# A transformer block on eight cores: the end of its attention rearranged (head 12's projections, x1's first tile, the down products)

## The chip, the cores and the metric

The kernel runs on one Trainium2 chip, as one program on all 8 NeuronCores, with no exchange between them. The time is the device time of the slowest core in microseconds. TensorE (PE) multiplies into PSUM, VectorE (DVE) and ScalarE (ACT) empty PSUM, GpSimd (POOL) works on SBUF, SyncE (SP) issues the transfers. PEld is TensorE's loading of weights.

## The reference

One block over x of 2 x 1024 x 512 in float32, layer norms without gains:

```python
x = x + layernorm(attn(layernorm(x), W_Q, W_K, W_V, W_O))   # 16 heads of 128, causal
x = x + layernorm(ffn(layernorm(x), w1, w3, w2))
# attn: softmax(q k^T / sqrt(128)) v, then sum over heads of z W_O
# ffn:  w1, w3, w2 made ternary (-s, 0, s; s = mean |w|); silu(h w1) * (h w3), then w2; hidden 1365
```

## The kernel before, in words

Each core owns 256 query rows of one of the two sequences, in two tiles of 128 (every fourth row, so causal work is even), and computes the keys and values of its whole sequence itself. A value that enters a product in full precision is split into a high and a low part; a product is then three (high by high, high by low, low by high: `TERMS`). ScalarE writes the high part ("hi", a copy out of PSUM) and VectorE the low one ("lo", PSUM less the high part). Weights are split by ScalarE and POOL.

The order of the work is written out by hand. `steps(h)` lists TensorE's steps of head `h`, `vector_steps(h)` and `scalar_steps(h)` those of VectorE and ScalarE; POOL follows the weight steps of `scalar_steps`. The steps are: S scores (tile 0 in one bank, tile 1 in two), T the transposes of the probabilities (three groups), K, Q and V the keys, queries and values of coming heads, Z the product of the probabilities with the values, Y their product with the input rows (for the second half of the keys, a pair of heads at a time), W what turns Y into values (`project_weighed`, in the last pair `project_last`), O the output projection of a head and tile (`output`, L1205, three products of 512 columns), after which VectorE adds the scaled result to `acc` (L949). "o" is the split of a head's output weights (L632 on ScalarE, L555 on POOL; `load_o` on SP waits for POOL's result of the head before). P packs probabilities on VectorE (L898).

Banks set who waits. O of head 12 goes to `tp[0]` and `tp[1]`, which T of head 14 uses next; O of head 13 goes to `accum[2]` and `tp[1]`, and T1 of head 15 needs `tp[1]` back:

```python
elif h == LAST and part == 1:
    pe.wait_ge(s_acc_free, done(("O", h - 2, 1)))
```

At the end of head 15 comes x1, the rows after attention (`x1_of`: sum L799, statistics L791 and L793; POOL makes the reciprocal root, L594 and L600; `x1_norm` L807). `x1_transpose` (L1214) turns it into one bank, `x1_hi` (L648) and `x1_lo` (L812) split it, and the feed-forward stage begins: `up` (L1293, six pieces, each w1 and w3), `silu` (L726), `gated` (L971), `g_transpose` (L1307), `down` (L1319). Before, `up` waits once for the low half of a whole tile of x1. VectorE also cuts w2 to ternary here (L831, L833), in the order of `FFN_EVACUATIONS`, and the third group of down products of a tile waits for the last cut. w2 is loaded a second time for it, by SP, once Q of head 15 is done. `FFN_STEPS` is TensorE's order in this stage.

Of the kernel before, what the change touches and what calls it, by code (L numbers as in the profile page):

```python
# [16 lines left out]
ALU = mybir.AluOpType  # L17
# [5 lines left out]
P = 128  # L23
# [51 lines left out]

def steps(h):
# [13 lines left out]
    if h % 2 == 0:  # L90
# [3 lines left out]
    return ahead + [y[0], y[1], *mean, ("Z", h, 0), y[2], y[3], ("half V", pair + 1, 1), ("W", h - 1, 0), ("V", pair + 1, 1),  # L94
                           ("W", h, 0), ("O", h - 1, 0), ("O", h - 1, 1)] + ([("O", h, 0), ("O", h, 1)] if h < LAST - 2 else [])


def vector_steps(h):
# [15 lines left out]
    return order + [y[0], *mean, *y[1:], ("W", h - 1, 0), ("V", h // 2 + 1, 1), ("W", h, 0), ("O", h - 1, 0), ("O", h - 1, 1)  # L114
                           ] + ([("O", h, 0)] if h < LAST - 2 else [])


def scalar_steps(h):
# [14 lines left out]
    order += [*y, ("W", h - 1, 0), ("V", h // 2 + 1, 1), ("W", h, 0)]  # L133
# [8 lines left out]
def is_use(op):  # L142
# [10 lines left out]

RING = [op for op in PE_ORDER if op[0] in ("Q", "V") or op[0] == "K" and op[2] == 0 and op[1]
# [10 lines left out]
             ("g", 3), ("down", 0), ("down", 1), ("g", 4), ("down", 2), ("g", 5), ("down", 3), ("down", 4), ("down", 5))  # L165
# [12 lines left out]
def block_kernel(nc, x, xq, mask_in, wkqo, wv, w1, w3, w2, out):  # L178
    ctx = ExitStack()
    with ctx:  # L180
# [85 lines left out]
        rowsum, rowsum1, rinv = few(3), few(1), few(2 * QT)  # L266
# [48 lines left out]
        def bank(op):  # L315
# [9 lines left out]
            if n < HEADS - 2 and op not in (("O", LAST - 2, 0), ("O", LAST - 2, 1)):  # L325
# [3 lines left out]
            if kind == "O":  # L329
                return tp[1] if part and n != LAST - 1 else accum[2]  # L330
# [65 lines left out]
        def y_places(op):  # L396

            y, sums = y_rows[:, op[2]], bank(op).rearrange("p (b l q) -> p b l q", b=2, l=2)
            return y[:, :, 0, :], y[:, :, 1, :], sums[:, 0], sums[:, 1]

# [213 lines left out]
        def _(act):  # L614
# [135 lines left out]
        def _(dve):  # L750
# [44 lines left out]
            def x1_of(t):  # L795
# [4 lines left out]
                                               ALU.mult, ALU.add).then_inc(s_x1_sum, 1)  # L800
                dve.wait_ge(s_x1_sum, t + 1)
                statistics(1, t, x1_shifted[:, t, :])

            def x1_norm(t):
                n = 2 + t
                dve.wait_ge(s_lrstd[1], t + 1)
                nc.vector.tensor_scalar(x1n[:, t, :], x1_shifted[:, t, :], l_mv[:, 2 * n:2 * n + 1], l_rstd[:, n:n + 1],  # L807
                                        ALU.subtract, ALU.mult).then_inc(s_x1n, 1)

            def x1_lo(t):  # L810
                dve.wait_ge(s_x1hi, t + 1)
                nc.vector.tensor_tensor(x1nt[:, 1, :, q_tile(t)], tp[t][:, :].rearrange("p (c q) -> p c q", c=C),  # L812
                                        f32(x1nt[:, 0, :, q_tile(t)]), ALU.subtract).then_inc(s_x1lo, 1)
# [66 lines left out]
            for h in range(HEADS):  # L880
                sums, cuts = ABS_COUNT.get(h, 0), ternary_pieces(h)
                for op in vector_steps(h):
# [17 lines left out]
                    elif op[0] == "T":  # L900
                        n, r = 3 * h + op[2], QT * (h % 2)
# [18 lines left out]
                    elif op[0] == "x1":  # L920
                        x1_of(0)
                    elif op[0] == "x1n":
# [16 lines left out]
                    elif op[0] == "O":  # L939
                        t, r = op[2], QT * (op[1] % 2) + op[2]  # L940
# [53 lines left out]
            x1_of(1)  # L994
            x1_norm(1)
# [18 lines left out]
        def _(pe):  # L1014
# [170 lines left out]
            def output(op):  # L1185
# [6 lines left out]
                elif op == ("O", LAST - 2, 0):  # L1192
                    pe.wait_ge(s_acc_free, done(("W", LAST - 2, 0)))
                elif op == ("O", LAST - 2, 1):
                    pe.wait_ge(s_t_free, 3 * (LAST - 1) + 2)
                elif op == ("O", LAST - 1, 0):
                    pe.wait_ge(s_acc_free, done(("O", LAST - 2, 0)))
                elif op == ("O", LAST, 0):
                    pe.wait_ge(s_acc_free, done(("O", LAST - 1, 0)))
                elif op == ("O", LAST - 1, 1):  # L1200
                    pe.wait_ge(s_acc_free, done(("O", LAST, 0)))
# [7 lines left out]
            def x1_transpose(t):  # L1209
                pe.wait_ge(s_x1n, t + 1)  # L1210
# [178 lines left out]
```

## Time and profile before

| | |
|---|---|
| time, three runs | 366.12, 366.15, 366.26 us (median 366.15) |
| profiled execution | 366.05 us |
| span of its slowest core | 364.2 us (all cores 360.1 to 364.2) |
| PE busy | 351.4 us, 96% of the span, 2112 products |
| DVE, ACT, POOL busy | 264.3, 158.3, 93.5 us |
| PE in the chain that ended last | 87% |

A span runs from a core's first to its last instruction; the execution is longer than that by what lies around it. The clock is the share of TensorE's full speed that was granted. A row of a timeline merges neighbours of one form: "x6" is six instructions, and the number in brackets is the engine's idle time before them with what ended it. Ends of products are modelled; the start of the next row tells the pace.

### The profile page before, as it was taken

Reading aid. Unit: us, or ns where it says so; the run is one execution under the profiler, and the core shown is the slowest. Engines: PE = TensorE matmul, PEld = TensorE weight load, DVE = VectorE, ACT = ScalarE, POOL = GpSimd, SP = SyncE. Lnnn points to the kernel's source line nnn. Section 1 sums busy time; section 2 is a strip of 40 time slices with the busy share of each in tenths; the row PEclk is TensorE's granted clock in tenths of the full one; section 3 lists DMA queues with packets and bytes.
Section 4 is the critical chain, followed back from the end, with each engine's and each line's share of the span. In section 5 each row is a group of like instructions: output and inputs, shape, how many; then the busy total and the mean of one; then the engine's idle time right before and its main releaser. Section 6 shows DMA issues by size and latency. Waiting matters only on the chain.

```text
span 364.2 us, 5504 instructions; the slowest of 8 cores (360.1 to 364.2 us)
## 1 busy us (share of the span) xinstructions
PE 351.4 (96%) x2112; PEld 311.5 (86%) x2112; DVE 264.3 (73%) x563; ACT 158.3 (43%) x332; POOL 93.5 (26%) x83
## 2 busy tenths in 40 slices
PE   7899999999999999999999999999999998989993
PEld 7878889888989898989898988898899877958872
DVE  5875495979674859564888698868885856678874
ACT  1475563437254624462356236533644244123320
POOL 3362840233024212412241224032404011011001
PEclk9999999999999999999999999999999998789998
DMA  7993292131383111202211211130113027000001
GB/s 193 329 325 113 90 326 79 58 88 30 99 336 88 29 58 59 84 10 82 58 44 46 86 49 44 53 88 1 31 58 88 0 70 278 1 2 0 0 2 58
DMA packets 9098, 32.14 MB, mean 88 GB/s; under 512 B 1136, under 2 KB 1264, under 8 KB 8304
## 3 DMA queue, kind: packets, MB, share of 16 engines
q1 hardware_dynamic: 9072, 31.79, 27.8%
q8 instruction: 17, 0.28, 0.3%
q14 instruction: 9, 0.07, 0.1%
HBM read 31.26 MB, written 0.52 MB: 87 GB/s over the span
## 4 chain that ended last, share of the span: by engine, by line
PE 87%; DVE 7%; DMA 1%; ACT 1%; POOL 1%; issue 1%; SPq 0%; POOLq 0%; DVEq 0%
PE score L1043 12%; PE accum L1043 12%; PE accum L1073 11%; PE score L1095 8%; PE accum L1055 6%; PE tp L1155 6%; PE score L1293 4%; PE tp L1113 4%; PE accum L1205 3%; PE tp L1156 3%; PE tp L1205 3%; PE accum L1319 2%; PE accum L1135 2%; PE score L1135 2%; PE accum L1180 1%; DMA ternary_f<-x 1%
## 5 line engine op out<-in xcount | busy, mean ns | idle before, releaser
L555 POOL TENSOR_TENSOR w_kqo<-raw_kqo,w_kqo 128x512 fp32r<-128x512 f32 x16 | 20.7, 1292 | 131.2 <-ACT w_kqo L632 131.2
L691 ACT ACTIVATE probs<-score,small 128x512 f32<-128x512 f32 x48 | 32.8, 686 | 49.6 <-DVE small L886 34.5
L1073 PE MATMUL accum<-w_v,tokens 128*128 128x256 f32 x384 | 50.7, 286 | 0.0
L1043 PE MATMUL score<-tokens,w_kqo 128*128 128x512 f32 x192 | 48.0, 398 | 0.0
L1073 PEld LDWEIGHTS accum<-w_v,tokens 128*128 128x128 f32 x384 | 47.3, 191 | 0.2 <-issue 0.2
L1043 PE MATMUL accum<-tokens,w_kqo 128*128 128x512 f32 x192 | 46.3, 390 | 0.0
L1043 PEld LDWEIGHTS accum<-tokens,w_kqo 128*128 128x128 f32 x192 | 36.0, 188 | 7.6 <-DVE w_kqo L772 0.2
L1043 PEld LDWEIGHTS score<-tokens,w_kqo 128*128 128x128 f32 x192 | 34.9, 188 | 6.8
L545 POOL TENSOR_TENSOR w_kqo<-raw_kqo,w_kqo 128x1024 fp32r<-128x1024 f32 x14 | 33.6, 2399 | 13.9 <-ACT w_kqo L628 13.9
L1095 PE MATMUL score<-keys,qt 128*128 128x512 f32 x144 | 35.9, 392 | 0.3 <-DVE qt L784 0.2
L1155 PE MATMUL tp<-by_rows 128*128 128x512 f32 (+1 forms) x116 | 32.6, 346 | 0.0
L565 POOL TENSOR_TENSOR w_v<-raw_v,w_v 128x1024 fp32r<-128x1024 f32 x7 | 16.8, 2404 | 61.3 <-ACT w_v L639 61.3
L1095 PEld LDWEIGHTS score<-keys,qt 128*128 128x128 f32 x144 | 26.4, 188 | 6.3 <-DVE qt L784 0.7
L1156 PE MATMUL tp<-by_rows 128*128 128x256 f32 (+1 forms) x116 | 27.3, 253 | 0.0
L1055 PE MATMUL accum<-tokens,w_kqo 128*128 128x256 f32 x192 | 26.8, 288 | 0.1
L787 DVE TENSOR_TENSOR keys<-score,keys 128x512 fp32r<-128x512 f32 x16 | 11.1, 691 | 20.8 <-ACT keys L644 20.8
L904 DVE TENSOR_TENSOR by_rows<-tp,by_rows 128x512 fp32r<-128x512 f32 x32 | 22.0, 687 | 4.8 <-ACT by_rows L697 4.8
L1055 PEld LDWEIGHTS accum<-tokens,w_kqo 128*128 128x128 f32 x192 | 23.9, 189 | 0.5 <-issue 0.5
L706 ACT ACTIVATE y_rows<-tp 128x256 fp32r<-128x256 f32 x29 | 11.2, 386 | 29.3 <-PE tp L1156 29.3
L1155 PEld LDWEIGHTS tp<-by_rows 128*128 128x128 f32 x116 | 22.4, 193 | 1.6
L787 DVE TENSOR_TENSOR values<-accum,values 128x512 fp32r<-128x512 f32 x16 | 10.9, 689 | 17.3 <-ACT values L644 17.3
L1156 PEld LDWEIGHTS tp<-by_rows 128*128 128x128 f32 x116 | 22.6, 195 | 0.4
(158 smaller groups left out, 710.8 us busy)
## 6 DMA issues: line engine op xcount, KB each, us to landing
raw_kqo<-wkqo SPq DMA_DIRECT2D x14, 512.0 KB, 3.6
ternary_f<-w SPq DMA_DIRECT2D x2, 2816.0 KB, 10.5
raw_kqo<-wkqo SPq DMA_DIRECT2D x18, 256.0 KB, 2.7
raw_v<-wv SPq DMA_DIRECT2D x7, 512.0 KB, 3.5
ternary_f<-x SPq DMA_DIRECT2D x8, 256.0 KB, 6.4
ternary_f<-w SPq DMA_DIRECT2D x1, 1536.0 KB, 7.9
tokens_f<-w SPq DMA_DIRECT2D x1, 1536.0 KB, 7.3
ternary_f<-w SPq DMA_DIRECT2D x1, 1280.0 KB, 7.9
```

The source lines that it names most:

```text
L545: nc.gpsimd.tensor_tensor(w_kqo[:, n % 2, 1, 0:2 * D], raw_kq(n), f32(w_kqo[:, n % 2, 0, 0:2 * D]), ALU.subtract).then_inc(s_kq, 1)
L555: nc.gpsimd.tensor_tensor(w_kqo[:, n % 2, 1, 2 * D:3 * D], raw_kqo[:, 2 * D:3 * D], f32(w_kqo[:, n % 2, 0, 2 * D:3 * D]), ALU.subtract).th ...
L691: nc.scalar.activation(probs[:, PLACES[n]:PLACES[n] + HALF], score[n][:, :], ACT.Exp, bias=negmax[:, t:t + 1], scale=1.0 if n == 1 else -1 ...
L787: nc.vector.tensor_tensor(lo, src, f32(hi), ALU.subtract).then_inc(s_acc_free, 1)
L904: nc.vector.tensor_tensor(lo, t_bank(op[2]), f32(hi), ALU.subtract).then_inc(s_t_free, 1)
L1043: ins = nc.tensor.matmul(bank(op)[:, :], w_kqo[:, head % 2, a, c * E:(c + 1) * E], xnt[:, b, c, half_of(half)], start=(c == 0 and n == 0), ...
L1055: ins = nc.tensor.matmul(dst, w_kqo[:, head % 2, a, D + c * E:D + (c + 1) * E], own[:, b, c, :, 0:OWN], start=(c == 0 and n == 0), stop=(c ...
L1073: ins = nc.tensor.matmul(bank(op)[:, k * 2 * E:(k + 1) * 2 * E], xnt[:, a, c, q_tile(2 * part + k)], w_v[:, pair % 2, b, c * 2 * E:(c + 1) ...
L1095: ins = nc.tensor.matmul(score[tile + half][:, :], qt[:, a, q_tile(tile)], kt[:, b, half_of(half)], start=(n == 0), stop=(n == 2))
L1155: nc.tensor.matmul(sums[:, :, first:P], x_rows[:, 0, j, q_tile(c)], p[:, :, q], start=(j == 0), stop=False)
L1156: ins = nc.tensor.matmul(sums[:, 0:2, first:P], x_rows[:, 1, j, q_tile(c)], p[:, 0:2, q], start=False, stop=(j == HK - 1))
L1205: ins = nc.tensor.matmul(bank(op)[:, :], zt[:, h % 2, a, z_tile(t)], w_kqo[:, (h + 1) % 2, b, 2 * D:3 * D], start=(n == 0), stop=(n == 2))
```

## The change

Nine things, in the order of the diff. (1) At the end of head 13, W of head 13 goes ahead of the second half of V, on all engines (`in_turn`). (2) O of head 12 leaves the end of head 13 and is done first thing in head 15. (3) O of head 13, both tiles, follows head 15's scores; on VectorE it stands between the last score reduction and P. (4) The split of head 14's output weights moves from head 14 to head 15, after the first exponential. (5) The held projections take `tp[0]`, `tp[1]` and, one after the other, `accum[2]` (`HELD`); T0 and T1 of head 15 wait for the first tiles of heads 12 and 13. (6) Reciprocals of row sums are kept for four heads instead of two. (7) x1's first tile is normalised, turned and split in two halves of 256 columns, into `tp[0]` and `score[2]`; its statistics (`x1_statistics`, taken out of `x1_of`) come after the last Y split on VectorE; `x1_norm`, `x1_transpose`, `x1_hi` and `x1_lo` all go part by part, as `x1_hi` below. (8) `up` takes the high part of a half, then its low part, with a wait for each. (9) The last transposes of g go ahead of the third group of down products. The diff takes away no product; the words "no products of nothing there" answer to no line of it.

```diff
+def in_turn(h, values, weighed):
+    return [values, weighed] if h < LAST - 2 else [weighed, values]
 def steps(h):
     if h == LAST:
-        return [("O", h - 2, 0), s[0], s[1], ("O", h - 2, 1), ("Z", h - 1, 0), ("Z", h - 1, 1), t[0], t[1], t[2],
+        return [("O", h - 3, 0), ("O", h - 3, 1), s[0], s[1], ("O", h - 2, 0), ("O", h - 2, 1), ("Z", h - 1, 0), ("Z", h - 1, 1), t[0], t[1], t[2],
...
-    return ahead + [y[0], y[1], *mean, ("Z", h, 0), y[2], y[3], ("half V", pair + 1, 1), ("W", h - 1, 0), ("V", pair + 1, 1),
-                           ("W", h, 0), ("O", h - 1, 0), ("O", h - 1, 1)] + ([("O", h, 0), ("O", h, 1)] if h < LAST - 2 else [])
+    return ahead + [y[0], y[1], *mean, ("Z", h, 0), y[2], y[3], ("half V", pair + 1, 1), ("W", h - 1, 0),
+                    *in_turn(h, ("V", pair + 1, 1), ("W", h, 0))] + ([("O", n, t) for n in (h - 1, h) for t in range(QT)] if h < LAST - 2 else [])
 def vector_steps(h):
     if h == LAST:
-        return [("O", h - 2, 0), *s, ("O", h - 2, 1), ("Z", h - 1, 0), t[0], t[1], t[2], ("O", h - 1, 0),
-                ("Z", h, 0), y[0], ("O", h, 0), y[1], y[2], ("x1", h, 0), y[3], ("x1n", h, 0), ("W", h - 1, 1), ("W", h, 1),
+        return [("O", h - 3, 0), ("O", h - 3, 1), *s[:3], ("O", h - 2, 0), ("O", h - 2, 1), s[3], ("Z", h - 1, 0), t[0], t[1], t[2], ("O", h - 1, 0),
+                ("Z", h, 0), y[0], ("O", h, 0), y[1], y[2], ("x1", h, 0), y[3], ("x1s", h, 0), ("W", h - 1, 1), ("x1n", h, 0), ("W", h, 1),
                 ("O", h - 1, 1), ("X", h, 0), ("O", h, 1)]
 def scalar_steps(h):
     if h == LAST:
-        return [*s, ("Z", h - 1, 0), t[0], t[1], t[2], ("o", h + 1, 0), ("Z", h, 0), *y, ("W", h - 1, 1), ("W", h, 1),
+        return [s[0], ("o", h, 0), s[1], ("Z", h - 1, 0), t[0], t[1], t[2], ("o", h + 1, 0), ("Z", h, 0), *y, ("W", h - 1, 1), ("W", h, 1),
     if h == HEADS - 2:
-        return [s[0], ("o", h + 1, 0), s[1], ("K", h + 1, 0), t[0], ("K", h + 1, 1), t[1], t[2], ("Q", h + 1, 0)]
+        return [*s, ("K", h + 1, 0), t[0], ("K", h + 1, 1), t[1], t[2], ("Q", h + 1, 0)]
+HELD = [op for op in PE_ORDER if op[0] == "O" and op[1] >= LAST - 3 and op not in (
+    ("O", LAST - 3, 0), ("O", LAST - 2, 0), ("O", LAST, 1))]
...
-             ("g", 3), ("down", 0), ("down", 1), ("g", 4), ("down", 2), ("g", 5), ("down", 3), ("down", 4), ("down", 5))
+             ("g", 3), ("down", 0), ("down", 1), ("g", 4), ("g", 5), ("down", 2), ("down", 3), ("down", 4), ("down", 5))
-        rowsum, rowsum1, rinv = few(3), few(1), few(2 * QT)
+        rowsum, rowsum1, rinv = few(3), few(1), few(4 * QT)
+            if kind == "O" and n >= LAST - 3:
+                return {(LAST - 3, 0): tp[0], (LAST - 2, 0): tp[1], (LAST, 1): tp[1]}.get((n, part), accum[2])
+        def x1_parts(t):
+            if t == 0:
+                return (slice(0, 2), tp[0], 1), (slice(2, C), score[2], 2)
+            return (slice(0, C), tp[1], 3),
             def x1_hi(t):
-                act.wait_ge(s_x1t, t + 1)
-                nc.scalar.activation(x1nt[:, 0, :, q_tile(t)], tp[t][:, :].rearrange("p (c q) -> p c q", c=C), ACT.Copy
-                                     ).then_inc(s_x1hi, 1)
+                for chunks, bank_of, n in x1_parts(t):
+                    act.wait_ge(s_x1t, n)
+                    nc.scalar.activation(x1nt[:, 0, chunks, q_tile(t)], by_chunk(bank_of, chunks), ACT.Copy).then_inc(s_x1hi, 1)
...
             def transpose_probs(h, part):
-                if part < 2 and h and h % 2 == 0:
+                if part < 2 and 0 < h < LAST - 1 and h % 2 == 0:
                     pe.wait_ge(s_acc_free, done(("O", h - 2, part)))
-                elif h == LAST and part == 1:
-                    pe.wait_ge(s_acc_free, done(("O", h - 2, 1)))
+                elif h == LAST and part < 2:
+                    pe.wait_ge(s_acc_free, done(("O", LAST - 3 + part, 0)))
             def output(op):
+                elif h >= LAST - 3:
+                    if op in (("O", LAST - 3, 0), ("O", LAST - 2, 0)):
+                        pe.wait_ge(s_t_free, 3 * (LAST - 1) + 1 + h - (LAST - 3))
+                    elif op != ("O", LAST, 1):
+                        at = HELD.index(op)
+                        pe.wait_ge(s_acc_free, done(HELD[at - 1] if at else ("W", LAST - 3, 0)))
             def up(i):
-                pe.wait_ge(s_x1lo, t + 1)
                 for w in range(2):
-                    for c in range(C):
-                        for b in range(2):
+                    for chunks, _, n in x1_parts(t):
+                        for b in range(2):
+                            pe.wait_ge((s_x1hi, s_x1lo)[b], n)
+                            for c in range(chunks.start, chunks.stop):
                                 first = w * MC * D + c * MC * P
...
```

## Rows read from the trace of the kernel before

**Rows 1.** the cores: span and mean granted clock.
```profile
...
core 2: 362.1 us, clock 0.988
```
**Rows 2.** TensorE's timeline, core 3, heads 13 to 15: start us, us, engine, line, form.
```profile
...
286.48 1.60 PE L1205 MATMUL tp<-w_kqo,zt 128*128 128x512 f32 x6
287.93 2.21 PE L1095 MATMUL score<-keys,qt 128*128 128x512 f32 x9
...
297.90 0.85 PE L1205 MATMUL accum<-w_kqo,zt 128*128 128x512 f32 x3
299.00 1.20 PE L1095 MATMUL score<-keys,qt 128*128 128x512 f32 x4 [0.24 <-DVE qt L784]
```
**Rows 3.** TensorE's timeline, core 3, head 15 and feed-forward.
```profile
...
303.63 0.62 PE L1113 MATMUL tp<-identity,probs 128*128 128x128 f32 x4
305.14 0.66 PE L1113 MATMUL tp<-identity,probs 128*128 128x128 f32 x4 [0.89 <-DVE acc L949]
...
306.30 0.35 PE L1135 MATMUL accum<-by_rows,values 128*128 128x256 f32 x1 [0.40 <-DVE by_rows L904]
...
312.51 1.63 PE L1205 MATMUL accum<-w_kqo,zt 128*128 128x512 f32 x3
...
324.70 5.73 PE L1293 MATMUL score<-ternary,tokens 128*128 128x512 f32 x24
...
351.64 1.63 PE L1319 MATMUL accum<-tokens,by_rows 128*128 128x512 f32 x6 [0.30 <-DVE tokens L833]
```
**Rows 4.** TensorE's timeline, core 4, head 15.
```profile
...
305.67 0.36 PE L1135 MATMUL accum<-by_rows,values 128*128 128x256 f32 x1 [0.40 <-DVE by_rows L904]
...
316.63 0.39 PE L1167 MATMUL accum<-y_rows,w_v 128*128 128x256 f32 x1 [1.45 <-DVE y_rows L844]
...
320.44 5.75 PE L1293 MATMUL score<-ternary,tokens 128*128 128x512 f32 x24 [0.72 <-DVE tokens L812]
```
**Rows 5.** TensorE's timeline, core 0, head 15.
```profile
...
306.14 0.36 PE L1135 MATMUL accum<-by_rows,values 128*128 128x256 f32 x1 [0.40 <-DVE by_rows L904]
...
321.51 6.03 PE L1293 MATMUL score<-ternary,tokens 128*128 128x512 f32 x24
```
**Rows 6.** stretches, first core 3, then core 4: us, PE busy, clock, DMA, GB/s.
```profile
...
309.30:312.50 3.20, 3.20 (x12) 0.50 0.00 0
321.00:324.70 3.70, 3.57 (x11) 0.54 0.00 0
...
309.30:312.50 3.20, 3.20 (x24) 1.00 0.00 0
```
**Rows 7.** ScalarE's timeline, core 3, head 15.
```profile
...
304.28 0.60 ACT L697 ACTIVATE by_rows<-tp 128x512 fp32r<-128x512 f32 x1 [0.28 <-PE tp L1113]
```
**Rows 8.** VectorE's timeline, core 3, head 15.
```profile
...
303.87 0.56 DVE L898 TENSOR_TENSOR probs<-probs 128x384 f32<-128x384 f32 x1 [1.51 <-ACT probs L691]
...
305.52 0.68 DVE L904 TENSOR_TENSOR by_rows<-tp,by_rows 128x512 fp32r<-128x512 f32 x1
...
307.27 1.21 DVE L910 TENSOR_TENSOR small<-small 128x1 f32<-128x1 f32 x1
```
**Rows 9.** GpSimd's timeline, core 3, head 15.
```profile
...
307.20 1.27 POOL L555 TENSOR_TENSOR w_kqo<-raw_kqo,w_kqo 128x512 fp32r<-128x512 f32 x1 [14.53 <-ACT w_kqo L632]
```
**Rows 10.** VectorE's timeline, core 4, x1's first tile.
```profile
...
314.89 0.69 DVE L791 BATCH_NORM_STATS2 small<-values_f 128x6 f32<-128x512 f32 x1
...
315.72 0.39 DVE L842 TENSOR_TENSOR rest<-score,y_rows 128x256 f32<-128x256 f32 x1
...
316.81 0.55 DVE L807 TENSOR_SCALAR values_f<-values_f,small 128x512 f32<-128x512 f32 x1 [0.23 <-POOL small L600]
...
319.69 0.69 DVE L812 TENSOR_TENSOR tokens<-tp,tokens 128x512 fp32r<-128x512 f32 x1 [0.32 <-ACT tokens L648]
```
**Rows 11.** DMA issues of core 3, at 292.7 and 298.5: KB, us to landing.
```profile
...
raw_kqo<-wkqo SPq DMA_DIRECT2D x1, 256.0 KB, 2.6
...
tokens_f<-w SPq DMA_DIRECT2D x1, 1280.0 KB, 10.1
```

More of the change, by code:

```diff
@@ L132, in scalar_steps @@
         return order + ([("nat", 0, n) for n in range(HK)] if h == 0 else []) + [("V", h // 2 + 1, 0)]
[L133 removed]
+    order += [*y, ("W", h - 1, 0), *in_turn(h, ("V", h // 2 + 1, 1), ("W", h, 0))]
     return order + ([("v", (h + 3) // 2, 0)] if (h + 3) // 2 < PAIRS else [])
@@ L324, in bank @@
                 return (tp[1], score[1], score[2], score[0])[part] if n == PAIRS - 1 else tp[part % 2]
-            if n < HEADS - 2 and op not in (("O", LAST - 2, 0), ("O", LAST - 2, 1)):
+            if kind == "O" and n >= LAST - 3:
+                return {(LAST - 3, 0): tp[0], (LAST - 2, 0): tp[1], (LAST, 1): tp[1]}.get((n, part), accum[2])
+            if n < HEADS - 2:
                 if kind == "O":
@@ L328, in bank @@
                 return accum[2] if n % 2 == 0 else score[1]
-            if kind == "O":
-                return tp[1] if part and n != LAST - 1 else accum[2]
             if part == 0:
@@ L806, in x1_norm @@
                 dve.wait_ge(s_lrstd[1], t + 1)
-                nc.vector.tensor_scalar(x1n[:, t, :], x1_shifted[:, t, :], l_mv[:, 2 * n:2 * n + 1], l_rstd[:, n:n + 1],
-                                        ALU.subtract, ALU.mult).then_inc(s_x1n, 1)
+                for chunks, _, _ in x1_parts(t):
+                    cols = slice(chunks.start * P, chunks.stop * P)
+                    nc.vector.tensor_scalar(x1n[:, t, cols], x1_shifted[:, t, cols], l_mv[:, 2 * n:2 * n + 1],
+                                            l_rstd[:, n:n + 1], ALU.subtract, ALU.mult).then_inc(s_x1n, 1)
             def x1_lo(t):
-                dve.wait_ge(s_x1hi, t + 1)
-                nc.vector.tensor_tensor(x1nt[:, 1, :, q_tile(t)], tp[t][:, :].rearrange("p (c q) -> p c q", c=C),
-                                        f32(x1nt[:, 0, :, q_tile(t)]), ALU.subtract).then_inc(s_x1lo, 1)
+                for chunks, bank_of, n in x1_parts(t):
+                    dve.wait_ge(s_x1hi, n)
+                    nc.vector.tensor_tensor(x1nt[:, 1, chunks, q_tile(t)], by_chunk(bank_of, chunks),
+                                            f32(x1nt[:, 0, chunks, q_tile(t)]), ALU.subtract).then_inc(s_x1lo, 1)
             abs_done, rests = [0], [0]
@@ L1209, in x1_transpose @@
             def x1_transpose(t):
-                pe.wait_ge(s_x1n, t + 1)
                 pe.wait_ge(s_acc_free, done(("Z", LAST, 0) if t == 0 else ("O", LAST, 1)))
-                for c in range(C):
-                    ins = nc.tensor.transpose(tp[t][:, c * P:(c + 1) * P], x1n[:, t, c * P:(c + 1) * P], identity[:, :])
-                ins.then_inc(s_x1t, 1)
+                for chunks, bank_of, n in x1_parts(t):
+                    pe.wait_ge(s_x1n, n)
+                    for at, c in enumerate(range(chunks.start, chunks.stop)):
+                        ins = nc.tensor.transpose(bank_of[:, at * P:(at + 1) * P], x1n[:, t, c * P:(c + 1) * P],
+                                                  identity[:, :])
+                    ins.then_inc(s_x1t, 1)
             def keep_busy(count):
@@ L1289, in up @@
                 for w in range(2):
-                    for c in range(C):
+                    for chunks, _, n in x1_parts(t):
                         for b in range(2):
-                            first = w * MC * D + c * MC * P
-                            ins = nc.tensor.matmul(up_bank(i, w), x1nt[:, b, c, q_tile(t)],
-                                                   tern_f32r[:, first + cols.start:first + cols.stop],
-                                                   start=(c == 0 and b == 0), stop=(c == C - 1 and b == 1))
+                            pe.wait_ge((s_x1hi, s_x1lo)[b], n)
+                            for c in range(chunks.start, chunks.stop):
+                                first = w * MC * D + c * MC * P
+                                ins = nc.tensor.matmul(up_bank(i, w), x1nt[:, b, c, q_tile(t)],
+                                                       tern_f32r[:, first + cols.start:first + cols.stop],
+                                                       start=(c == 0 and b == 0), stop=(c == C - 1 and b == 1))
                 ins.then_inc(s_up, 1)
```

28 lines of the change are left out of this document (13 added, 15 removed).

## The prediction

> **What bounds the kernel now.** I read the views in this order. The spans and clocks of the cores say which core counts: the time is that of the slowest core, core 3, with a span of 364.2 us in an execution of 366.05, so 1.85 us lie around it. The median of the three runs shown is 366.15; sums below go against 366.05, and 0.10 is added at the end. Core 2 ends at 362.1 [rows 1].
>
> TensorE's timeline then shows that TensorE is the bound and where it is not full. Through heads 13 and 14 one product follows another, so what leaves TensorE there is won in full [rows 2]. In the last head it waits: 0.89 us ahead of T1, its second group of transposed probabilities, for an `acc` addition on VectorE, then 0.40 for T0's low half ahead of the first product with the values, which I call Z from here [rows 3]. Later it waits 1.45 for the last of the `y_rows` splits and 0.72 for x1's low half ahead of the first up product (core 4, [rows 4]), and 0.30 for the last cut of w2 ahead of the third down product [rows 3].
>
> The clock is the larger part. From Z to the first up product core 4 needs 14.77 us (305.67 to 320.44), core 0 needs 15.37 (306.14 to 321.51), core 3 needs 18.40 (306.30 to 324.70) [rows 3 to 5]. The work is the same. The granted clock tells why: core 3 has 0.50 from 309.3 to 312.5, the lower of the two levels, 1.2 against 2.4 GHz, where core 4 has 1.00, and 0.54 again from 321.0 to 324.7 [rows 6]. Core 0 pays for one fall, late, 0.60; core 3 pays 3.63 for two, so its first one costs 3.03. Ahead of that first fall TensorE did nine transposes and two waits between 303.63 and 306.30, 2.67 us, and core 4 did the same and kept its clock: the waits are just long enough to lose it on some cores.
>
> **The change, part by part.** *Head 12's projections leave the end of head 13.* Two groups of three products go: 286.48 to 287.93, 1.45 us [rows 2]. W of head 13 goes ahead of the second half of V; both are the same products in another order. W's split must be done before the second score tile of head 14 writes its bank; V's second half (twelve products of half the width of those six, so also about 1.45) and the first score tile now lie between, longer than one copy and two additions over 256 columns (0.4 each by 0.39 in [rows 10]). I take the whole 1.45; without that cover up to 0.6 of it would be lost.
>
> *They come back at the head of head 15.* Six products stand where three did. They began at 297.90, so the scores begin at 299.35 instead of 299.00: the three already covered most of the wait for Q's split. T0 came 4.63 after the scores (303.63 less 299.00). It now has three more products ahead of it, half of 1.45, so it begins at 299.35 + 4.63 + 0.73 = 304.71. T1 no longer waits for an addition, since its bank is freed early in the head. The two additions of head 13, about 0.7 each (0.68 for 512 columns [rows 8]), go where VectorE waited 1.51 for the exponentials [rows 8], so they are covered by that wait and no more than just. Z then waits for T0 alone: 0.65 to ScalarE's copy (303.63 to 304.28 [rows 7]), 0.60 for the copy and a step of 0.03, and 0.78 from VectorE's low half to Z (305.52 to 306.30 [rows 3, 8]). That is 306.77 against 306.30, 0.47 later. Both parts together: -1.45 + 0.47 = -0.98. The wait of 0.89 goes, but what is late next is T0's low half, with one wait of about 1.1 us. If VectorE is late for it, as it was before (305.52, though the copy was there at 304.9), up to 0.6 is lost.
>
> *Head 14's output weights move.* Their copy, POOL's subtraction and the load behind them move from head 14 into head 15, after the first exponential. On SP the load of head 15's output weights is queued behind POOL's result, and behind that load stands the second load of w2. The copy ends at the latest when VectorE's wait of 1.51 begins (303.87 + 0.35 - 1.51 = 302.71), POOL adds 1.27 [rows 9], so the load is issued at about 304.1. It lands in 2.6 when alone [rows 11], and with a copy of 0.60 and POOL's 1.27 the weights are there at about 308.6; the projection that needs them began at 312.51 on core 3 and would now at 312.98 [rows 3]. w2 is cut only after the first gate, some 15 us later. Cost nothing, with the bound from above in the rivals.
>
> *x1's first tile.* VectorE's statistics over x1 (314.89 to 315.72, 0.83 on core 4) go behind the last `y_rows` split, so that split and the last products of W come 0.83 sooner and the wait of 1.45 shrinks to 0.62 [rows 4, 10]. Normalising waits for the statistics and is 0.83 later: 317.64 instead of 316.81. From there to x1's low half VectorE took 2.88, with 0.32 idle [rows 10]; one split of W, about 0.5 (two additions, each half as wide as that of 0.39), now stands ahead of it, so the first low half begins near 317.64 + 2.88 - 0.32 - 0.5 = 319.7. With 0.42 for half of it the low products begin at 320.1, and two high products, about 0.5, run before. That is as if the stage began at 319.6 instead of 320.44: -0.8. Bounds: +0.2, if the halves' added steps (two copies, two subtractions, two normalisations in place of one each) eat it and a copy more; -1.3 if the products of the high halves cover more.
>
> *Down products.* The last three transposes go ahead of the third group and fill the wait of 0.30; four of this kind take about 0.45 (305.14 and 0.66 with its pipelined end), three some 0.3. I take -0.25, bounds 0 and -0.30. VectorE sets that wait; its own idle time in front of gates lets it follow the earlier start. The added waits on TensorE ask for halves whose writers run in the same order; queued behind each is the whole stage, which waited for all of x1 before. The diff takes away no product: nothing for that. More columns for the reciprocals cost nothing either.
>
> Sum without the clock: -0.98 - 0.8 - 0.25 = -2.03.
>
> *The clock.* The second fall came with a wait of 1.45 and one of 0.72; of these 0.62 and a shorter one stay, and I take the fall as gone: -0.60. The first: from T0 to Z it was 2.67 us, now 306.77 - 304.71 = 2.06, again nine transposes and a single wait, with the same small products behind. Two of eight cores lost their clock there, and one is enough. No row shows a stretch in between; I take it to stay, since 2.06 is nearer to 2.67 than to the stretches without a wait. Bounds: 0 and -3.03.
>
> 366.05 - 2.03 - 0.60 + 0.10 = 363.5.
>
> **The rivals.** *The first fall goes too.* For it: the stretch is shorter and core 4 kept its clock even through the longer one. Against it: one core of eight is enough. Then core 2 is the slowest: 362.1 - 2.63 + 1.85 + 0.10 = 361.4.
>
> *Head 15's output weights come late, slower than before.* Place: the projection that began at 312.51. Price: a load behind others took 10.1 [rows 11]; with that, weights at 304.1 + 10.1 + 1.9 = 316.1, a stall of 3.1, and an empty TensorE loses the clock once more, 3.03: 363.5 + 6.1 = 369.6. It decides from a landing of about 7 us on. Against it: the load is issued ahead of w2's, not behind.
>
> *POOL holds VectorE.* A sum over one element per lane took 1.21, from 307.27, while POOL's subtraction ran from 307.20 for 1.27 [rows 8, 9]. The same subtraction for head 14 now ends near 304.1 and the packing of probabilities on VectorE, two operands out of SBUF, begins near 304.2. If POOL is a little later the packing waits up to 1.27: 364.8. The Trainium skill (SBUF — State Buffer, "Who interferes with whom") has it that a VectorE instruction with two inputs from SBUF contends with GpSimd reading SBUF; by that rule, with which the sum of 1.21 agrees, the packing would wait and the additions out of PSUM would not.
>
> *The halves don't do what they say:* x1's part gives nothing, 364.3.
>
> **How the numbers follow.** Forecast 363.5 with 0.54; first fall gone 361.4 with 0.25; packing held 364.8 with 0.07; halves without effect 364.3 with 0.08; late weights 369.6 with 0.06. The range runs from the second case, with half a microsecond for its terms, to the packing case: 360.9 to 365.1. About 0.73 us, 0.2%, is what a measurement of this kernel can tell from no change: faster is below 365.4, slower above 366.9. Faster 0.89, since all but the last case lie there, less 0.05 for terms that are off together; same 0.04; slower 0.07.
>
> **What would show it.** Right: six products ahead of head 15's scores and no wait ahead of T1; one wait of about 1.1 ahead of Z; the wait for the last `y_rows` split near 0.6; the first up products ahead of the low half; no 0.30 ahead of the third down group. The clock at 0.50 behind Z on at least one core, and at 1.00 ahead of the up products. Wrong: no core with a low clock there (361.4), a wait ahead of Z over 1.6, a wait of head 15's projection for POOL, or a wait ahead of T1 for the packing.

## The result: 1.5% faster, and 2.4 us faster than forecast

Time after: 361.11 us (359.90 to 361.22, four runs) against 366.20 of the kernel before (366.12 to 367.01), ratio 0.985 [0.982, 0.987]. The forecast was 363.5: a gain of 2.7 where 5.1 came. The profiled execution took 361.18 with a span of 359.4. Slow executions, in which two or more cores of a die had a mean clock of 0.94 or less, are left out of every median and count below, 8 of 62 of the kernel before.

The cores of after answer [rows 1]; those not shown have 356.9 to 358.0.

```profile
core 2: 359.4 us, clock 0.994
...
core 4: 357.7 us, clock 0.996
```

TensorE's timeline, core 2, the slowest of after, heads 13 to 15 and feed-forward (start us, us, engine, line, form), answering [rows 2 to 5]:

```profile
285.24 1.65 PE L1099 MATMUL accum<-w_v,tokens 128*128 128x256 f32 x12
286.73 2.23 PE L1121 MATMUL score<-keys,qt 128*128 128x512 f32 x9
...
296.72 0.86 PE L1228 MATMUL tp<-w_kqo,zt 128*128 128x512 f32 x3
297.42 0.85 PE L1228 MATMUL accum<-w_kqo,zt 128*128 128x512 f32 x3
298.11 2.22 PE L1121 MATMUL score<-keys,qt 128*128 128x512 f32 x9
...
303.29 1.05 PE L1139 MATMUL tp<-identity,probs 128*128 128x128 f32 x8
...
305.37 0.35 PE L1161 MATMUL accum<-by_rows,values 128*128 128x256 f32 x1 [0.91 <-issue]
...
306.25 0.22 PE L1162 MATMUL accum<-by_rows,values 128*128 128x128 f32 x1
306.31 0.33 PE L1161 MATMUL tp<-by_rows,values 128*128 128x256 f32 x1
...
315.13 0.39 PE L1193 MATMUL accum<-y_rows,w_v 128*128 128x256 f32 x1 [0.54 <-DVE y_rows L867]
...
317.46 0.41 PE L1237 MATMUL tp<-identity,values_f 128*128 128x128 f32 x2 [0.37 <-DVE values_f L829]
...
319.35 6.53 PE L1319 MATMUL score<-ternary,tokens 128*128 128x512 f32 x24
...
346.23 0.92 PE L1333 MATMUL tp<-identity,raw_kqo 128*128 128x128 f32 x7
347.14 5.25 PE L1345 MATMUL accum<-tokens,by_rows 128*128 128x512 f32 x22
```

The scores of head 14 follow V's products at once; six products stand ahead of head 15's scores; T0 and T1 are one row without a wait; Z waits once, 0.91; the 1.45 for `y_rows` is 0.54, the 0.72 ahead of the up products is gone (0.37 ahead of x1's transposes is new), and so is the 0.30 among the down products.

Stretches of core 2 (us, busy PE, PEld, DVE, ACT, POOL, granted clock, DMA, GB/s), answering [rows 6]:

```profile
309.00:312.50 3.50, 3.50 (x24) 3.15 (x24) 3.18 (x9) 1.15 (x3) 0.26 (x2) 1.00 0.96 297
...
317.90:321.20 3.30, 3.30 (x10) 2.63 (x9) 3.13 (x7) 2.05 (x3) 0.00 (x0) 0.50 0.02 5
```

So behind Z the clock stays at 2.4 GHz, on this core and on all others. Core 2 alone falls to 1.2 GHz ahead of the end, late, at the start of the up products (in the last 0.6 to 3.4 us all cores of both kernels are at 1.2 GHz). In two of the other three executions one core is as long, 359.2 and 359.3, with a mean clock of 0.994 and 0.993; in the third, which took 359.90, none is above 358.1. That it is the late fall in those two as well is likely, but only the profiled execution shows it.

Where the time went, stage by stage on core 4, which keeps its clock in both profiles (starts on TensorE, counted from head 13's first score product, at 265.55 before and 266.02 after):

| stage | before | after | gain | forecast |
|---|---|---|---|---|
| T0 | 37.44 | 36.94 | 0.50 | 0.37 |
| Z, first group | 40.13 | 39.02 | 1.11 | 0.98 |
| first product with the input rows (Y) | 42.99 | 41.61 | 1.38 | 0.98 |
| last products of W | 51.08 | 48.78 | 2.30 | 1.81 |
| 17th up product | 58.67 | 56.16 | 2.51 | 1.78 |
| last down product | 88.48 | 85.60 | 2.88 | 2.03 |
| end | 94.52 | 91.69 | 2.83 | 2.03 |

The slowest core before, core 3, ended at 98.10, so its falls cost 3.58; core 2 of after ends at 93.05, so its fall costs 1.36. The span: -2.83 - 3.58 + 1.36 + 0.21 (head 13 starts later on core 2 than on core 3 before) = -4.84, from 364.2 to 359.4.

### The profile page after: what moved, and what is told of

Same layout as the page of the kernel before. It is cut to its first block, busy times and chain, and to the rows that moved or that the text cites. A ratio compares the mean times of both kernels' runs of the same rounds, so it can differ in the third digit from the quotient of the medians.

```text
span 359.4 us, 5507 instructions; the slowest of 8 cores (356.9 to 359.4 us)
## 1 busy us (share of the span) xinstructions
PE 347.9 (97%) x2112; PEld 309.2 (86%) x2112; DVE 263.1 (73%) x565; ACT 158.4 (44%) x333; POOL 93.6 (26%) x83
## 4 chain that ended last, share of the span: by engine, by line
PE 90%; DVE 4%; DMA 1%; POOL 1%; issue 1%; ACT 0%; SPq 0%; POOLq 0%; DVEq 0%
PE score L1069 12%; PE accum L1069 12%; PE accum L1099 11%; PE score L1121 9%; PE accum L1081 6%; PE tp L1181 6%; PE score L1319 4%; PE tp L1139 4%; PE tp L1228 3%; PE accum L1228 3%; PE accum L1345 3%; PE tp L1182 3%; PE accum L1161 2%; PE score L1161 2%; PE accum L1206 2%; DMA ternary_f<-x 1%
## 5 line engine op out<-in xcount | busy, mean ns | idle before, releaser
L1181 PE MATMUL tp<-by_rows 128*128 128x512 f32 (+1 forms) x116 | 31.8, 339 | 0.0
L1181 PEld LDWEIGHTS tp<-by_rows 128*128 128x128 f32 x116 | 21.8, 188 | 1.5
L715 ACT ACTIVATE by_rows<-tp 128x512 fp32r<-128x512 f32 x32 | 19.1, 599 | 8.2 <-PE tp L1139 7.4
```

The lines of the kernel that those rows point to most:

```text
L1181: nc.tensor.matmul(sums[:, :, first:P], x_rows[:, 0, j, q_tile(c)], p[:, :, q], start=(j == 0), stop=False)
```

## The experiments

Stage times below are on cores that keep their clock, counted in the same way. Differences of a few tenths are read from these stages, since medians of such runs scatter by half a microsecond.

### Why the first fall went

**e10_before_filled.** Kernel before, with four products of nothing (nobody reads their result) between T0 and Z:

```diff
+ of_nothing(accum[2], 3)   # ahead of T1
+ of_nothing(accum[2], 1)   # behind T2
```

> The kernel before with four products whose result nobody reads in the waits between T0 and Z of head 15, three ahead of T1 and one behind T2. Nothing else is changed, and Z should begin when it did (40.1 after head 13's first score product). Theory A: no core loses the clock behind Z; the slowest core then has the late fall alone: 366.15 - 3.0 = 363.1. Rival B, in which the products at the head of head 15 matter: the fall stays, 366.1. If the added products delay T1 there is up to 0.7 on top.

Measured: ratio 0.996 [0.994, 0.998], Z at 40.12 to 40.17 as before, no core at half clock behind Z, the late fall on six. With nothing made shorter, busy waits are enough to remove the first fall.

**e1_o12_back.** Kernel after, head 12's six products back at the end of head 13, so that none stands ahead of head 15's scores, where the kernel before has three (VectorE's order and the waits follow):

```diff
- [("O", h - 3, 0), ("O", h - 3, 1), s[0], s[1], ...      # head 15
+ [s[0], s[1], ...
+ ("O", h - 1, t) for t in range(QT)                      # end of head 13
```

> The changed kernel with head 12's projections put back to the end of head 13; all else stays. Theory A: TensorE's clock depends on how long TensorE stands between T0 and Z of head 15; that stretch stays at about 2.1 us, so no core loses the clock behind Z, and the time rises only by the products that are no longer covered: Z comes about 1.1 us later (40.1 against 39.0 after the first product of head 13's scores), 362.2. Rival B: the six products at the head of head 15 keep the clock; then one to three cores show 0.50 behind Z and the slowest core pays about 3 us: 365.

Measured: 361.89 (361.07 to 362.78). Z at 40.14 to 40.21, the end at 92.75 to 92.89, T0 to Z 2.07; no core low behind Z, the late fall on two. TensorE's timeline, core 0, where it now waits ahead of head 15's scores:

```profile
299.32 2.33 PE L1121 MATMUL score<-keys,qt 128*128 128x512 f32 x9 [0.93 <-DVE qt L802]
```

The six products are not what keeps the clock.

**e2_wait_longer.** Kernel after, T0's low half held back by a reduction on VectorE whose result nobody reads:

```diff
+ nc.vector.tensor_reduce(padding, mask_low[:, 0:512], AX.X, ALU.max)   # ahead of T0's low half
```

> The changed kernel with one useless reduction over 512 columns on VectorE between the arrival of T0's copy and T0's low half in head 15, so that the stretch from T0 to Z is about 2.7 us again, as long as before the change, now with one wait of about 1.55. Theory A: some cores lose the clock behind Z again (0.50 for some microseconds) and the time is 361.1 + 0.65 + 3.0 = 364.8. Rival B: the six products ahead keep the clock, no core falls there, 361.8.

Measured: 362.16 (361.07 to 362.61). T0 to Z is 2.67 again, now with a single wait of 1.51, and the fall is back, but on one core of eight and half as long as on core 3 before. Stretches of core 3 of this kernel:

```profile
308.10:311.30 3.20, 3.20 (x12) 2.81 (x12) 1.24 (x3) 0.28 (x1) 0.87 (x1) 0.50 0.96 280
311.50:314.50 3.00, 3.00 (x22) 2.78 (x21) 2.34 (x6) 0.77 (x2) 0.00 (x0) 1.00 0.96 379
```

and of core 3 of the kernel before, at half clock for both:

```profile
307.50:310.80 3.30, 3.30 (x12) 3.01 (x13) 1.15 (x2) 0.28 (x1) 0.97 (x1) 0.50 0.03 12
310.90:314.20 3.30, 3.30 (x12) 2.91 (x12) 2.08 (x6) 0.38 (x1) 0.00 (x0) 0.50 0.00 0
```

It cost 1.5, not 3.

**e12_back_longer.** Both of these at once (the two diffs above together). As in e1, all six products go; none stays ahead of head 15's scores, not the three of which the expectation speaks.

> Kernel after with both suspects for the first fall undone: head 12's second half of projections back at the end of head 13 (three products, not six, ahead of head 15's scores, as in e1_o12_back) and the useless sum of 512 columns on VectorE ahead of T0's low half (as in e2_wait_longer), so that T0 to the first product with the values takes 2.67 us as in the kernel before. Both theories: that product at 40.75 us after head 13's first score product, the end at 93.3 to 93.4 on a core that keeps its clock. Theory A (only the length of the stretch decides): as in e2_wait_longer, one core in eight or so at half clock behind that product, for 3.41 us, costing 1.5; median about 362.8 to 363.5. Rival B (the products ahead of the scores count as well, and only with both undone is it the stretch of the kernel before): two or more cores of eight, at half clock for 6.8 us as in the kernel before, costing about 3; median 364.5 to 365.5. Rival C (what follows decides, such as the projection that now stands ahead of T1): no fall, 362.4.

Measured: 362.89 (361.99 to 363.74). Z at 40.74 to 40.81, the end at 93.3 to 93.5, one core of eight low behind Z, again short, costing 1.6; over ten executions no span above 362.0. Rival B fell, Theory A held: the stretch of the kernel before is not yet rebuilt. What the kernel before has besides is a third wait. Core 0 of the kernel before, the end of Z's first group and the start of its second:

```profile
307.03 0.22 PE L1136 MATMUL accum<-by_rows,values 128*128 128x128 f32 x1
307.33 0.36 PE L1135 MATMUL tp<-by_rows,values 128*128 128x256 f32 x1
```

From start to start 0.30, where after has 0.06 (306.25 to 306.31 above): 0.24 of waiting, which no bracket names. The second group needs the low halves of T1 and T2, and T1's transposes had waited 0.89.

**e15_first_wait and e17_third_wait.** Kernel before, with only the first or only the third of its three waits filled:

```diff
+ of_nothing(accum[2], 3)   # e15: ahead of T1
+ of_nothing(accum[2], 1)   # e17: ahead of Z's second group
```

> Kernel before with three products of nothing in the wait of 0.89 us ahead of T1 and nothing else; the waits of 0.40 and 0.26 stay. No stage moves (first product with the values at 40.13 to 40.2 us after head 13's first score product). Theory A (what counts is how long TensorE has next to nothing to do from T0 to the first values product; the first wait is most of it): no core at half clock behind that product in any execution, so no core span above 362.8 us, where the kernel before reaches 363.4 to 364.8 on about one core in nine; median about 363.9, as in e10_before_filled. Rival T (the later waits are enough by themselves): spans of 363.4 and above on some cores, median 365 or more.

> Kernel before with one product of nothing in the wait of 0.26 us ahead of the second group of values products; the waits of 0.89 and 0.40 stay. No stage moves by more than 0.2. Theory A: the first two waits bring the fall, so it stays as often as in the kernel before: about one core in nine with a span of 363.4 us or more, median about 365.4. Rival L (the third wait is what makes the fall last 6.8 us instead of 3.4): no core above about 362.8; the cores that fall lose 1.5 us, median 363.5 to 364.2.

Measured: e15 363.55, ratio 0.996 [0.994, 0.997]; e17 ratio 0.997 [0.994, 0.999]. In 54 executions of the kernel before, over these comparisons, 45 core spans of 432 were 363.2 us or more, 44 of them at the mean clock of 0.983 that cores 3 and 5 have in the profile. They lie in 33 executions; these took 365.0 to 366.7, the 21 others 363.4 to 364.5. In e15 one span of 96 is that long (363.7, but at 0.987), in e17 none of 56, in e10 none of 56. TensorE's timeline of e15, core 0, in which the two later waits stay:

```profile
304.34 0.66 PE L1119 MATMUL tp<-identity,probs 128*128 128x128 f32 x4 [0.21 <-DVE acc L949]
...
305.50 0.36 PE L1141 MATMUL accum<-by_rows,values 128*128 128x256 f32 x1 [0.40 <-DVE by_rows L904]
```

For e15 Theory A held but for that one span. For e17 it fell and Rival L held: the first two waits, 0.91 and 0.40, were whole there, and the long fall did not come. In its profile no core fell behind Z at all, so that a fall of 3.4 us is left there, as Rival L had it, is not shown; the late fall is on all eight cores, in e15 on three. So T0 to Z, 2.67 to 2.69 in e17 as before, does not decide alone: what counts reaches as far as Z's second group, and filling its first or its last wait is enough to remove the long fall; the middle wait was not filled by itself. The change shortened that stretch at both ends: 303.63 to 307.50 on core 3 before, 303.29 to 306.31 on core 2 after, with one wait in place of three. How the share of falls depends on each wait is open.

### What made x1's stage shorter

**e3_x1_whole.** Kernel after without the halves:

```diff
- return (slice(0, 2), tp[0], 1), (slice(2, C), score[2], 2)
+ return (slice(0, C), tp[0], 1),
...
```

> Kernel after with x1's first tile whole again: one copy on ScalarE, one subtraction and one normalisation on VectorE, one bank. The statistics stay behind the last y_rows split, and the up products still take all the high parts ahead of the low ones. Theory H (the halves carry a part of the 1.11 us by which x1's stage got shorter): the first transposes wait for a normalisation over 512 columns (0.55 us in the kernel before) in place of half of one (0.37), 0.18 later; the four transposes and one copy of 0.63 stand ahead of the first up product; the low part is covered by four high products. First up product 0.25 later, at 52.55 us after head 13's first score product instead of 52.31; the 17th at 56.4 instead of 56.15; end 91.9 to 92.0 instead of 91.7. Rival N (the halves do nothing, since the order high before low covers the copy either way): 56.15 and 91.7. Rival L (the low part sets the stage, so the halves are nearly all of what the moved statistics did not give): the product stream waits for the low part at about 319.2, so the 17th product at 56.9 or later, end 92.4.

Measured: 360.79 (360.54 to 361.53); 17th up product at 56.40, last down product 0.2 later. Theory H: the halves give 0.24.

**e4_stats_back.** Kernel after with the statistics ahead of the last split:

```diff
- ("x1", h, 0), y[3], ("x1s", h, 0), ("W", h - 1, 1), ("x1n", h, 0), ("W", h, 1),
+ ("x1", h, 0), ("x1s", h, 0), y[3], ("x1n", h, 0), ("W", h - 1, 1), ("W", h, 1),
```

> Kernel after with VectorE's statistics over x1's first tile back ahead of the last y_rows split (0.86 us of VectorE there); the halves and the order of the up products stay. Theory S (the moved statistics shorten the stage, but only by what the later normalisation does not take back): the last products of W 0.85 later, at 49.63 us after head 13's first score product instead of 48.78; the wait of 0.37 for the normalised x1 goes; 17th up product at 56.65 instead of 56.15, end 92.2 instead of 91.7. Rival T (only one wait is traded for another): 56.15 and 91.7. Rival F (all of it is the statistics, the halves only follow): 57.0 and 92.5.

Measured: 361.54 (360.99 to 362.19). On cores that keep the clock the last products of W come at 49.70, 0.92 later, but the 17th up product at 56.30, 0.15 later: Rival T is nearest, one wait traded for another. TensorE's timeline, core 1:

```profile
315.31 0.39 PE L1193 MATMUL accum<-y_rows,w_v 128*128 128x256 f32 x1 [1.45 <-DVE y_rows L867]
...
318.27 4.93 PE L1319 MATMUL score<-ternary,tokens 128*128 128x512 f32 x21
```

The long wait of 1.45 is back, and with it the late fall, on three of eight cores, 1.1 to 1.6 each. One profile could not tell three from one, but all of them together can. Where this wait is about 1.45 (before, e10, e15, e17, e4, e14), 31 of 48 cores fall late; where it is about 0.54 (after, e1, e2, e12, e3, e13, e5), 5 of 56; where it is filled (e6, e8), none of 16. Fewer late falls, more than the 0.15, are what the moved statistics are worth.

**e13_low_first.** Kernel after, the first up product waiting for every low part:

```diff
+ pe.wait_ge(s_x1lo, x1_parts(0)[-1][-1])   # if i == 0
```

> Kernel after in which the first up product waits for every low part of x1's first tile, as all of them did in the kernel before; halves, statistics and the order of the products stay. e3_x1_whole and e4_stats_back took back 0.24 and 0.15 of the 1.11 us by which x1's stage got shorter. Theory U (the rest is that the products of the high parts no longer wait for the low parts): the second low half ends at 319.16 on core 4, so the first up product comes at 53.2 us after head 13's first score product instead of 52.31 and the 17th at 56.95 to 57.0 instead of 56.15; end 92.4 to 92.5. Rival S (the rest is that halves and statistics only pay together): the 17th at 56.15 to 56.3. The longer wait also puts the late fall of the clock on more cores, 1.4 on each.

Measured: 360.96 (360.53 to 361.72); first up product at 53.22, the 17th at 56.98, the end 0.8 later. TensorE's timeline, core 1:

```profile
319.57 3.69 PE L1320 MATMUL score<-ternary,tokens 128*128 128x512 f32 x15 [0.76 <-issue]
```

Theory U: on cores that keep their clock, 0.83 of the stage comes from taking the high parts' products ahead of the low ones. The times do not show it, 360.96 against 361.11: the late fall, expected on more cores at 1.4 each, is on one, where it costs 0.85, so that this core ends at 93.26 where core 2 of after ends at 93.05.

**e14_head_alone.** All of x1's part and the down order undone, in the kernel after:

```diff
- return (slice(0, 2), tp[0], 1), (slice(2, C), score[2], 2)
+ return (slice(0, C), tp[0], 1),
...
- y[3], ("x1s", h, 0), ("W", h - 1, 1), ("x1n", h, 0),
+ ("x1s", h, 0), y[3], ("x1n", h, 0), ("W", h - 1, 1),
- for b in range(2):                       # up(): high, then low
-     pe.wait_ge((s_x1hi, s_x1lo)[b], n)
-     for c in range(chunks.start, chunks.stop):
+ pe.wait_ge(s_x1lo, n)
+ for c in range(chunks.start, chunks.stop):
+     for b in range(2):
- ("g", 4), ("g", 5), ("down", 2),
+ ("g", 4), ("down", 2), ("g", 5),
```

> Head 12's part of the change alone: kernel after with x1's first tile whole, its statistics ahead of the last y_rows split, the up products waiting for all low parts in the old order, and the old order of the first down products. Theory P (the parts add): as in the kernel before from the weighed tokens on, 1.38 to 1.40 earlier: last products of W at 49.7, 17th up product at 57.27, last down product at 87.1, end 93.1 us after head 13's first score product on a core that keeps its clock; no core at half clock behind the first product with the values, which is at 39.02; the late fall on most cores, 0.6 each; median 361.8 to 362.6. Rival F (the first fall left because of the later parts too): some core at half clock there, 3 us more, median 364.5 or above. Rival Q (x1's part and the down order take back part of what the head gives): end below 92.8.

Measured: 362.27 (361.94 to 363.35), ratio 0.993 [0.990, 0.996]. Last products of W at 49.70, 17th up product at 57.34, last down product at 87.15, end 93.16; no core low behind Z, the late fall on five of eight, 0.8 to 0.9 each. Theory P: the parts add. x1's part is 57.34 - 56.16 = 1.18, of which the three runs above took back 0.83 + 0.24 + 0.15 = 1.22.

### The down order

**e5_down_order.**

```diff
- ("g", 4), ("g", 5), ("down", 2),
+ ("g", 4), ("down", 2), ("g", 5),
```

> Kernel after with the old order at the first down products: the third group ahead of the sixth group of transposes. Theory D (the transposes fill the wait for the last cut of w2): a wait of about 0.3 us is back ahead of the third down group, and from the first to the last down product it takes 11.24 us as in the kernel before, not 10.86; up to the first down product nothing changes. Rival E (the 0.38 comes from somewhere else, such as the other times at which the gates end): 10.86 stays, no wait.

Measured: ratio 0.991 [0.987, 0.994]; the last down product at 85.94 in place of 85.60, first down product unmoved. Theory D, and its wait, core 1:

```profile
345.08 1.61 PE L1345 MATMUL accum<-tokens,by_rows 128*128 128x512 f32 x6 [0.30 <-DVE tokens L856]
```

### Two tries for more

**e6_x1_filled.** Kernel after, three products of nothing in x1's waits:

```diff
+ of_nothing(accum[2], 2)   # ahead of W's last products
+ of_nothing(tp[1], 1)      # ahead of x1's transposes
```

> The changed kernel with three products whose result nobody reads: two ahead of the last products of W (a wait of 0.54) and one ahead of x1's transposes (a wait of 0.37). Theory A': the fall that remains after the change (core 2, ahead of the up products) comes from these waits; filled, no core falls there and each execution is like the one of 359.9: 359.8 to 360.0. Rival C: the fall has another cause, or the products come in the way; then 361.1 or up to 0.5 more, with one core still at 0.50 there.

Measured: 360.46 (359.84 to 360.73), ratio 0.986 [0.982, 0.989]; no core at half clock ahead of the end, all stages as in after. That the late fall goes when its waits are filled agrees with Theory A', but by this profile alone it is none of eight against one of eight. Against 361.11 of after the ranges overlap, so a gain over it is not shown by the times.

**e8_late_filled.** The same, and head 13's second projection moved behind T2 (VectorE's order follows, and ScalarE's copy of head 15's output weights waits for that projection):

```diff
- s[0], s[1], ("O", h - 2, 0), ("O", h - 2, 1), ("Z", h - 1, 0), ("Z", h - 1, 1), t[0], t[1], t[2],
+ s[0], s[1], ("O", h - 2, 0), ("Z", h - 1, 0), ("Z", h - 1, 1), t[0], t[1], t[2], ("O", h - 2, 1),
```

> A try for a faster kernel: after, with head 13's second projection (three products) moved in the last head from ahead of the scores to the wait between T2 and the first product with the values, its addition behind VectorE's part for T2, and three products of nothing (two ahead of the last x1 transposes' wait, one behind it) that keep TensorE busy in x1's waits. Theory G: the scores of head 15 start 0.7 us earlier and the wait ahead of the values products is filled with needed work, so every stage from there on is 0.6 earlier: first product with the values at 38.4 instead of 39.02 us after head 13's first score product, 17th up product at 55.55, end 91.0; no clock below 1.00 ahead of the end; median about 359.9, against 360.5 for the filling alone. Rival V (VectorE, not TensorE, sets the stages between the values products and the up products, since its additions are only moved): the values products come 0.6 earlier but the 17th up product stays at 56.15 and the end at 91.6. Rival K (the moved addition delays the split of T1 or T2): the values products not earlier than 39.0.

Measured: ratio 0.989 [0.985, 0.993], runs of 359.54 to 362.30. Z at 38.47 (0.55 sooner), the 17th up product at 55.82 and the end at 91.3 (0.35 sooner): between Theory G and Rival V. Its slowest core, core 2, is 2.0 longer than the median of the others. Of this 1.3 is lost ahead of head 13, with a fall of the clock at 9.3 us. The rest shows the forecast's rival of late weights, in small. ScalarE and then TensorE:

```profile
308.29 0.63 ACT L651 ACTIVATE w_kqo<-raw_kqo 128x512 fp32r<-128x512 f32 x1 [2.33 <-DMA raw_kqo<-wkqo]
...
310.38 0.93 PE L1237 MATMUL accum<-w_kqo,zt 128*128 128x512 f32 x3 [0.63 <-POOL w_kqo L572]
```

The copy of the weights waits 2.33 for their load, which took 4.8, where core 3's waits 0.19 for one of 2.7, and the projection waits for POOL behind it; the last products of W come 0.5 later. No version is shown to beat after.

## Why the forecast missed

**The step that failed: "I take it to stay, since 2.06 is nearer to 2.67".** The first fall went. The stretch from T0 to Z did come out at 2.08 with one wait (forecast 2.06 and about 1.1, measured 0.91), but it was the wrong stretch: it left out the wait of 0.24 ahead of Z's second group, which also went, and e17 shows that the long fall needs that one too. As far as Z's second group the stretch went from 3.87 to 3.02. Core 3's falls cost 3.58 at the end; the forecast took 0.60 of that as gone and let the rest stay. The 54 executions also show that 366.15 is the kernel with that fall, and 363.4 to 364.5 the kernel without it.

**"I take the fall as gone: -0.60" failed on the other side.** The wait of 1.45 shrank to 0.54 as forecast (0.62), and the late fall left most cores: six of eight before, one of eight after, five in e14. But one core of eight is enough, which the forecast said of the first fall and not of this one. It now costs 1.36 on that core, where before it cost 0.8 to 1.0 at the end: before, the stretch holds a wait of 0.72 ahead of the up products (core 4), which is gone at half clock (core 0), so part of the slow work went into waiting time.

**Head 12's part, mechanism right, 0.40 too small.** Head 13 gives 1.39 of its 1.45. Z gained 1.11 instead of 0.98, since T0 came 5.19 behind the scores and not 5.36, and Y gained 1.38, the third wait again.

**x1's stage, -0.8, was mis-sized and misattributed.** It gave 1.18 without the clock. The forecast built its 0.8 from a low part half as long (320.44 to 320.1, about 0.3) and two high products ahead of it (about 0.5); the moved statistics left nothing in it, since normalising starts as much later as the last split comes sooner. e3 puts the halves at 0.24 and e4 the statistics at 0.15. The term that was too small is the order of the up products, 0.83 in e13: in the kernel before every up product waited for all low parts; now only the low products do. The forecast let two high products run ahead, in the halves' account; e3 shows that with the tile whole four do, so that the order alone covers most of the low part.

**Down, -0.25,** measured 0.34: the wait of 0.30 and a little of the transposes.

**The rivals.** "The first fall goes too" (361.4, chance 0.25) is the one that came, by its mechanism; that its time is met to 0.3 is luck in part. On core 2 the stages gave 0.80 more than it summed and head 13 started 0.39 sooner (266.35 for 266.74); against that the late fall, which it, too, took as gone with 0.60, costs 0.57 more than before (1.36 for 0.79). The 0.39 has nothing to do with the change: the rival's base, core 2's 362.1, holds a fall at 8.5 us, and head 13 starts at 265.55 to 266.14 on the other cores. Core 2 of before:

```profile
8.50:11.80 3.30, 3.30 (x17) 3.30 (x17) 2.67 (x6) 2.21 (x4) 1.42 (x3) 0.50 0.98 295
```

Late weights did not come: their copy waits 0.48 for the load on core 2 and POOL is done at 307.67, 1.4 ahead of the projection at 309.06. POOL did not hold the packing. VectorE, core 2 of after, answering [rows 8]:

```profile
302.86 0.56 DVE L921 TENSOR_TENSOR probs<-probs 128x384 f32<-128x384 f32 x1 [0.25 <-ACT probs L709]
...
304.57 0.69 DVE L927 TENSOR_TENSOR by_rows<-tp,by_rows 128x512 fp32r<-128x512 f32 x1 [0.63 <-ACT by_rows L715]
...
306.04 0.15 DVE L933 TENSOR_TENSOR small<-small 128x1 f32<-128x1 f32 x1
```

and POOL there, answering [rows 9]:

```profile
301.17 1.29 POOL L572 TENSOR_TENSOR w_kqo<-raw_kqo,w_kqo 128x512 fp32r<-128x512 f32 x1 [23.07 <-ACT w_kqo L649]
306.39 1.28 POOL L572 TENSOR_TENSOR w_kqo<-raw_kqo,w_kqo 128x512 fp32r<-128x512 f32 x1 [3.92 <-ACT w_kqo L649]
```

Head 14's subtraction is done at 302.46, 0.40 ahead of the packing; head 15's starts behind the sum, which takes 0.15 where it took 1.21 beside POOL. On core 4, where POOL starts at 305.63 and the sum at 305.71, it takes 1.22 again. The Trainium skill (SBUF — State Buffer, "Who interferes with whom") has a VectorE instruction with two inputs from SBUF contend with GpSimd reading SBUF; the traces agree. T0's low half no longer waits for VectorE but VectorE for ScalarE's copy, 0.63.

## What to carry to other kernels

Ahead of a clock fall, list every wait by the distance from start to start, down to 0.2 us, and not only those in brackets: filling its first or its last wait removed the long fall here, so a change that removes one of these should be priced with the fall gone. Where the slowest of eight cores sets the time, a fall that left most cores still counts whole. When several edits of one stage shorten it, undo each by itself: the order of the products, which looked like a detail, gave 0.83 on cores that keep their clock, the moved work 0.15 and fewer late falls.

## What the runs showed of the hardware that was not expected

One product of nothing of 0.45 us, in a wait of 0.24, was enough to leave no long fall in 56 core spans, where 16 of 136 of the kernel before were that long beside it, though waits of 0.91 and 0.40 stood ahead of it; and a single wait of 1.51, longer than these two together, brought only a fall half as long, on one core of eight. The kernel before thereby had two groups of times, 1.5 to 2 us apart, with nothing between 364.5 and 365.0. A fall of 3.4 us near 8.5 to 9.3 us, far from everything that was changed, is on 7 of the 120 cores in the fifteen profiles; head 13 starts 1.0 later on them on average, so a single span can't be read without its clock.
